# A graph layer's opening: window rows of iteration 0 from loaded columns, and group 3's picks from iteration 1

## The chip, the cores and the metric

The kernel runs on one core of a Trainium2 chip. The metric is the device time of a whole execution in microseconds, the median of several. One execution was also taken with the hardware profiler; rows of its trace are quoted below by line numbers of the kernel before.

## What is computed

A message-passing layer of a graph network on 3125 nodes with 128 features and 53,125 edges, sorted by destination, with 64 edge features each:

```python
h_src, h_dst = node_features[src], node_features[dst]
messages = silu(concat([h_src, h_dst, edge_features]) @ W1 + b1) @ W2 + b2
aggregated = segment_sum(messages, dst) / clip(count, 1)
gate = sigmoid(concat([x, aggregated]) @ Wg + bg)
transform = tanh(concat([x, aggregated]) @ Wt + bt)
updated = gate * x + (1 - gate) * transform
out = layernorm(x + layernorm(updated) * gamma + beta)
```

All in float32.

## The kernel before

**Tiling.** Edges are taken in 26 iterations of four groups (`j` = 0 to 3, written (i,j) here), a group being four tiles of 128 edges. Nodes are 25 blocks of 128. The first product is split: `x @ W1[0:128]` gives a table of source rows and `x @ W1[128:256] + b1` a table of destination rows, both made first, kept in `pst` and stored in `psrc_d` and `pdst_d`.

**One group.** `load_edges` brings the destinations (`dstb`) and the edge features (into `lhs`). ScalarE turns destinations into a one-hot over a window of 64 nodes (`onehot_T`, L631 and L634). SP loads the window's 64 rows of `pdst_d` into `win` (L453); above them in `win` are the weights of the edge features, so that one product per tile, `pre_products` (L822), makes the destination part and the edge part. The source part comes in two ways. GpSimd gathers rows of `psrc_d` by index, one instruction per tile (L515), and VectorE adds them (`add_rows`, L1208, "row sum"). Or, for the last tile of groups 1 and 3 (`PICKED`), TensorE picks the rows: VectorE compares a row of source numbers with all node numbers (`pick_sources`, L1217, five instructions), and 75 bf16 products of 25 one-hot blocks with three bf16 parts of the source table add them in PSUM (L839, as 36 in `open_picks` and 39 later). Then ScalarE's SiLU (L668), aggregation by a one-hot product (`agg_products`, L879), a copy of the sums (`keep_sums`, L648), a product that shifts them to the window (L888), and VectorE's add to the node sums (`add_window`, L1230). GpSimd gathers (i+1,j) once the row sum of (i,j) is done. Three iterations later a block of nodes goes through gate and norm.

**Picking** begins in iteration 2 (`OPENING`). It needs the three parts: part 0 is a ScalarE copy of the table (L710), the rest is VectorE's difference (L1337), part 1 a copy of that (L715), part 2 again a difference (L1257). It also needs a row of sources: VectorE writes `src16` from a TensorE transpose, SP stores it as `src16_d` and loads one row per iteration into `srcb` (`load_sources`, L431), and ScalarE puts it in PSUM (`keep_sources`, L660).

**Opening.** Iteration 0 doesn't use the tables for sources: GpSimd gathers rows of `x` (L496), TensorE turns them (`turn_rows`, L850), VectorE copies them to `h` (L1330), TensorE multiplies with `w1s` (`first_rows`, L859) and adds the window part (`first_products`, L867), which waits for `win` and so for the stored `pdst_d`.

**Order of work.** Each engine runs its list in the order in which the code is written; nothing reorders it. SP's list in the opening is: loads, six stores of the tables (L421), the store of `src16` (L424), a wait for that store's end (L465), then the branch, the windows of iteration 0, and per group edges and windows of iteration 1. `body(i)` in every engine's section gives the order of an iteration, by j. What TensorE does in iteration i at step j is: aggregation of the group before, products two groups ahead, the shift, the second 39 picks of the next group, the first 36 of the one after it. `fold` (L780, L781) is two small weight products in iteration 1.

## Time and profile before

| what | us |
|---|---|
| median of 3 runs (494.45 to 497.37) | 496.56 |
| the profiled execution, its own time | 495.05 |
| its span, from the first to the last instruction | 493.1 |
| TensorE busy | 457.9 (93%) |
| VectorE busy | 392.4 (80%) |
| GpSimd busy | 356.8 (72%) |
| ScalarE busy | 305.5 (62%) |
| mean granted clock of TensorE | 0.984 |

The span is what the rows tell of; about 2 us of the execution's own time lie around it. TensorE's shares in 40 slices of 12.3 us are 5, 7, 6, 8 in tenths in the first four, then 9 in all but the last three: the opening is the first four slices. Waits, semaphores and the issue of DMAs count as idle, but for GpSimd's gathers, whose preparation is work of the engine.

### The profile page before, as it was taken

The page shows a single profiled execution, that of the slowest core. Times are in us where ns is not written, and L with a number is a line of the kernel's source. Part 1 is how long each engine was busy: PE and PEld are TensorE (multiplying, and loading weights), DVE is VectorE, ACT ScalarE, POOL GpSimd, SP SyncE. Part 2 cuts the span into 40 slices and gives each one's busy share as a digit, 9 for nine tenths or more (in the row PEclk, how much of TensorE's full clock was granted, in tenths as well). Part 3 has the DMA queues.
Part 4 walks back from the last instruction along what each step waited for, and adds up shares of the span by engine and source line. Part 5 has one row for each costly group of instructions (what it writes and reads, how often), then busy time and mean ns, then how long its engine had stood idle before and what let it go on. Part 6 is the DMA issues. An engine that isn't in the chain of part 4 may idle for free.

```text
span 493.1 us, 18816 instructions
## 1 busy us (share of the span) xinstructions
PE 457.9 (93%) x5756; PEld 410.1 (83%) x5757; DVE 392.4 (80%) x1267; ACT 305.5 (62%) x829; POOL 356.8 (72%) x381
## 2 busy tenths in 40 slices
PE   5768799999999999999999999999999999999860
PEld 5766699898998889989899989998988998898730
DVE  8873666978888888888878888888888888888675
ACT  2546866657666666665766666665666666656630
POOL 5775777777777777777777777777777777777731
PEclk9998999999999999999999999999999999999995
DMA  7975544545455455454455545545454554545410
GB/s 219 308 203 145 162 125 119 150 117 146 134 139 132 120 141 144 125 148 124 141 130 138 134 119 150 136 127 148 125 135 130 140 145 112 163 116 140 125 38 17
DMA packets 60841, 67.94 MB, mean 138 GB/s; under 512 B 13334, under 2 KB 40813, under 8 KB 60813
## 3 DMA queue, kind: packets, MB, share of 16 engines
q1 hardware_dynamic: 43565, 39.91, 28.6%
q0 software_dynamic: 11840, 24.27, 19.6%
q10 hardware_dynamic: 5408, 3.42, 2.5%
q8 instruction: 13, 0.21, 0.2%
q14 instruction: 15, 0.12, 0.1%
HBM read 62.66 MB, written 4.89 MB: 137 GB/s over the span
## 4 chain that ended last, share of the span: by engine, by line
PE 84%; DMA 4%; DVE 3%; SPq 3%; issue 2%; POOL 1%; DVEq 0%; ACT 0%; POOLq 0%
PE pre L839 38%; PE pre L822 21%; PE pagg L879 12%; PE pagg L888 3%; PE pnx L794 3%; PE pagg L882 3%; PE pna L812 2%; DMA w1d<-in_W 2%; POOL gath L515 1%; DMA src_d<-src 1%; PE pre L762 1%; SPq L411 1%; PE pnx L801 1%; SPq L421 1%; DMA win<-pdst_d 1%
## 5 line engine op out<-in xcount | busy, mean ns | idle before, releaser
L515 POOL DMA_INDIRECT gath<-psrc_d,idx x354 | 336.9, 952 | 111.8 <-issue 104.3
L839 PE MATMUL pre<-parts,pick 128*128 128x128 bf16 x3450 | 207.6, 219 | 0.0
L839 PEld LDWEIGHTS pre<-parts,pick 128*128 128x128 bf16 x3450 | 201.3, 99 | 3.1
L668 ACT ACTIVATE h<-pre 128x512 f32<-128x512 f32 x104 | 61.6, 593 | 93.8 <-DVE pre L1208 71.5
L822 PE MATMUL pre<-win,lhs 128*128 128x128 f32 x800 | 116.4, 289 | 1.9 <-issue 1.1
L1217 DVE TENSOR_TENSOR pick<-pna,node_ids 128x640 bf16<-128x640 uint16 x230 | 99.8, 484 | 5.1 <-ACT pna L660 2.5
L822 PEld LDWEIGHTS pre<-win,lhs 128*128 128x128 f32 x800 | 97.6, 192 | 7.2 <-issue 1.9
L879 PE MATMUL pagg<-h,onehot 128*64 128x128 f32 x832 | 68.9, 286 | 6.4 <-issue 4.0
L631 ACT ACTIVATE lhs<-dstb,base_col 64x512 f32<-64x512 int32 x104 | 73.4, 705 | 1.9 <-DMA lhs<-in_efT 1.2
L1208 DVE TENSOR_TENSOR pre<-pre,gath 128x512 f32<-128x512 f32 x100 | 63.3, 633 | 13.3 <-issue 7.4
L634 ACT ACTIVATE lhs<-lhs 64x512 f32<-64x512 f32 x104 | 65.2, 627 | 3.3
L879 PEld LDWEIGHTS pagg<-h,onehot 128*64 128x64 f32 x832 | 43.8, 137 | 17.8 <-issue 5.3
L648 ACT ACTIVATE sums<-pagg 128x128 f32<-128x128 f32 x104 | 28.4, 273 | 47.4 <-PE pagg L882 34.7
L1201 DVE TENSOR_TENSOR onehot<-iota_f,rel 128x256 f32<-128x256 f32 x104 | 43.9, 422 | 13.5 <-issue 9.3
L1230 DVE TENSOR_TENSOR aggcnt<-aggcnt,pagg 128x128 f32 x104 | 29.4, 283 | 17.5 <-PE pagg L888 16.6
L888 PE MATMUL pagg<-pair,sums 128*128 128x64 f32 x208 | 35.2, 251 | 1.1 <-ACT sums L648 1.1
L888 PEld LDWEIGHTS pagg<-pair,sums 128*128 128x128 f32 x208 | 31.9, 193 | 1.5 <-ACT sums L648 1.4
L882 PEld LDWEIGHTS pagg<-ident,cnt_use 64*128 64x128 f16 x104 | 9.7, 93 | 18.0 <-issue 18.0
L671 ACT ACTIVATE cnt_use<-cnt_win 64x1 f16<-64x1 f32 x104 | 21.1, 203 | 2.5
L496 POOL DMA_INDIRECT gath<-in_x,src_i x16 | 16.2, 1013 | 7.3 <-issue 4.6
L640 ACT ACTIVATE idx<-src_i 128x4 int32 (+1 forms) x96 | 19.4, 202 | 2.8 <-issue 1.0
L882 PE MATMUL pagg<-ident,cnt_use 64*128 64x64 f16 x104 | 20.9, 201 | 0.0
(150 smaller groups left out, 380.6 us busy)
## 6 DMA issues: line engine op xcount, KB each, us to landing
dstb<-in_dst_flat SPq DMA_DIRECT2D x100, 128.0 KB
lhs<-in_efT SPq DMA_DIRECT2D x100, 128.0 KB
gath<-psrc_d,idx POOLq DMA_INDIRECT x354
win<-pdst_d SPq DMA_DIRECT2D x104, 32.0 KB
xT_blk<-in_xT SPq DMA_DIRECT2D x25, 64.0 KB, 2.1
x_all<-in_x SPq DMA_DIRECT2D x25, 64.0 KB, 2.2
xT_all<-in_xT SPq DMA_DIRECT2D x6, 256.0 KB, 7.5
srcb<-src_d SPq DMA_DIRECT2D x23, 64.0 KB
```

Source lines behind the costliest of these rows:

```text
L515: nc.gpsimd.indirect_dma_start(out=gath[:, j, c, :], out_offset=None, in_=psrc_d, in_offset=bass.IndirectOffsetOnAxis(ap=idx[:, j, c:c + 1 ...
L631: nc.scalar.activation(edge_rows(i)[DE:P, j, :], dstb[DE:P, j, :], ACT.Abs, bias=base_col[DE:P, bass.ds(i * NG + j, 1)]).then_inc(away_rea ...
L634: nc.scalar.activation(edge_rows(i)[DE:P, j, :], edge_rows(i)[DE:P, j, :], ACT.Relu, bias=1.0, scale=-1.0, accum_out=cnt_win[DE:P, j:j + 1 ...
L668: nc.scalar.activation(h[:, j, :, :], pre[j][:, :].rearrange("p (c f) -> p c f", f=D), ACT.Silu).then_inc(h_ready, 1)
L822: mm = nc.tensor.matmul(pre[j][:, c * D:(c + 1) * D], lhsT=lhs[:, j, c * P:(c + 1) * P], rhs=win[:, j, :], start=True, stop=not (c == PC a ...
L839: mm = nc.tensor.matmul(pre[j][:, PC * D:(PC + 1) * D], lhsT=pick[PICKED.index(j)][:, b, :], rhs=parts[:, k, b, :], start=False, stop=(b = ...
L879: nc.tensor.matmul(pagg[j % SUMS][half_of:half_of + WIN, 0:D], lhsT=onehot[:, j, c, :], rhs=h[:, j, c, :], start=(c < 2), stop=(c >= 2))
L882: nc.tensor.matmul(pagg[j % SUMS][:, D + WIN:D + 2 * WIN], lhsT=cnt_use[DE:P, j:j + 1].to_broadcast([WIN, P]), rhs=ident16[DE:P, DE:P], st ...
L888: nc.tensor.matmul(pagg[j % SUMS][:, D:D + WIN], lhsT=sums[j % SUMS][:, :], rhs=pair[:, :], start=True, stop=True).then_inc(shift_done, 1)
L1201: nc.vector.tensor_tensor(onehot[:, j, :, :], i0, r0, ALU.is_equal).then_inc(oh_ready, 1)
L1208: nc.vector.tensor_tensor(z, z, gath[:, j, 0:gathers(i, j), :], ALU.add).then_inc(sum_done, 1)
L1217: pk = nc.vector.tensor_tensor(pick[q][:, b0:b0 + SPAN, :], row.rearrange("p (a e) -> p a e", a=1) .to_broadcast([P, SPAN, P]), node_ids[: ...
```

## The change

- Iteration 0's window rows: SP loads, for each group, 64 columns of the transposed x from the window's first node (`xw`); TensorE multiplies them with `w1d` (`first_columns`, ahead of chunk 12 of the tables); VectorE adds b1 and writes `win` (waits `xw_mm`). SP loads no window from `pdst_d` for iteration 0.
- Opening order: ScalarE clears `aggcnt` first and issues iteration 0's edge loads after the fourth load of x has landed, makes the four one-hots before the flag is read; VectorE copies two chunks before its preparation, and the first turned rows between the tables; TensorE turns group 0's rows ahead of chunk 5, then goes group by group through rows, turn and window products; VectorE makes the four one-hots of iteration 0 at once and splits the rest in two.
- Parts 1 and 2 are made later: part 1 in ScalarE's iteration 0, step 3, part 2 in VectorE's iteration 1, step 1.
- Group 3 is picked from iteration 1 on, group 1 from 2 as before (`OPENS`).

```diff
@@ -31,10 +31,15 @@
 AHEAD = 2
-OPENING = 2
+OPENS = {1: 2, 3: 1}
+OPENING = min(OPENS.values())
...
 FEW = 2
+EDGES_AT = 3
+SOON = 2
+TURN_AT = 5
+XW_AT = 12
@@ -411,6 +424,10 @@
             sp.dma_start(b1_bc[:, :], b1.to_broadcast([P, D])).then_inc(b1_in, 16)
+            sp.wait_ge(base_in, 16)
+            for j in range(NG):
+                base = load_base(sp, 0, j)
+                sp.dma_start(xw[:, j, :], xT[:, bass.ds(base, WIN)]).then_inc(xw_in, 16)
@@ -440,15 +457,16 @@
             def body(i):
+                if first(i):
+                    return
                 for j in range(NG):
-                    if not first(i):
-                        sp.wait_ge(pre_done[j], i)
-                    if j == 0 and is_picked(i, PICKED[0]):
+                    sp.wait_ge(pre_done[j], i)
+                    if j == 0 and is_picked(i, PICKED[-1]):
                         load_sources(i)
                     base = load_base(sp, i, j)
-                    if not first(i) and not (isinstance(i, int) and i == 1 and j < AHEAD):
+                    if not (isinstance(i, int) and i == 1 and j < AHEAD):
                         load_edges(sp, i, j)
-                    if first(i) and j == 0:
+                    if isinstance(i, int) and i == 1 and j == 0:
@@ -566,11 +584,12 @@
                                  ACT.Copy).then_inc(idx_ready, 1)
-            for j in range(NG):
-                load_edges(act, 0, j)
...
                                  ACT.Copy, scale=0.0).then_inc(zero_ready, 1)
+            act.wait_ge(xT_in[EDGES_AT], 16)
+            for j in range(NG):
+                load_edges(act, 0, j)
@@ -656,7 +672,8 @@
                     for q in range(NQ):
-                        act.wait_ge(pick_ready[q], i - OPENING)
+                        if not (isinstance(i, int) and i <= OPENS[PICKED[q]]):
+                            act.wait_ge(pick_ready[q], i - OPENS[PICKED[q]])
@@ -688,14 +705,18 @@
                         stage_tanh(*in_turn(closed(i, 1)))
-                    if j == 1 and near(i, j, NG) and is_picked(*near(i, j, NG)):
+                    if j == 1 and near(i, CLOSE, NG) and is_picked(*near(i, CLOSE, NG)):
                         keep_sources(near(i, j, NG)[0])
                     silu(i, j)
+                    if first(i) and j < NG - 1:
+                        onehot_T(1, j)
                     if first(i) and j == NG - 1:
                         next_idx(1, 0)
+                        act.wait_ge(rest_ready, 2)
+                        nc.scalar.activation(parts[:, 1, :, :], rest, ACT.Copy).then_inc(part_ready[1], 1)
                     if j == 0 and closed(i, 1) is not None:
                         stage_xg(*in_turn(closed(i, 1)))
-                    if j > 0 and near(i, j, 3) and not first(near(i, j, 3)[0]):
+                    if j > 0 and not first(i) and near(i, j, 3):
@@ -705,14 +726,15 @@
                         place_bias()
+            act.wait_ge(prep, BASE_COL)
+            for j in range(NG):
+                onehot_T(0, j)
+            act.wait_ge(flag_ready, 1)
+            bad_v = act.value_load(flag[0:1, 0:1], min_val=0, max_val=3 * P)
...
                 nc.scalar.activation(parts[:, 0, :, :], pst[:, 0, :, :], ACT.Copy).then_inc(part_ready[0], 1)
-                for j in range(NG):
-                    onehot_T(0, j)
                 load_weights()
-                act.wait_ge(rest_ready, 1)
-                nc.scalar.activation(parts[:, 1, :, :], rest, ACT.Copy).then_inc(part_ready[1], 1)
@@ -748,6 +770,28 @@
         def _(pe):
+            def turn_rows(j):
...
+            def first_columns():
+                pe.wait_ge(flag_ready, 1)
+                pe.wait_ge(src16_ready, 1)
+                pe.wait_ge(xw_in, 16 * NG)
+                for j in range(NG):
+                    mm = nc.tensor.matmul(pxw[DE:P, j * D:(j + 1) * D], lhsT=xw[:, j, :], rhs=w1d[:, :],
+                                          start=True, stop=True)
+                mm.then_inc(xw_mm, 1)
@@ -758,6 +802,10 @@
                         pe.wait_ge(*((psrc_sb, m + 1) if m < NCH else (pdst_sb, m - NCH + 1)))
+                    if n == TURN_AT:
+                        turn_rows(0)
+                    if n == XW_AT:
+                        first_columns()
@@ -826,10 +874,10 @@
             def open_picks(i, j):
-                if isinstance(i, int) and i == OPENING:
+                if isinstance(i, int) and i <= 2:
                     for k in range(PIECES):
                         pe.wait_ge(part_ready[k], 1)
-                pe.wait_ge(pick_ready[PICKED.index(j)], i - (OPENING - 1))
+                pe.wait_ge(pick_ready[PICKED.index(j)], i - (OPENS[j] - 1))
@@ -861,7 +899,8 @@
             def first_products(j):
-                pe.wait_ge(window_in[j], 16)
+                pe.wait_ge(xw_ready, 1)
+                pe.wait_ge(win_in, 16)
@@ -925,14 +964,11 @@
                 pe.wait_ge(pair_ready, 1)
+                pe.wait_ge(pdst_sb, NCH)
                 for j in range(NG):
-                    turn_rows(j)
-                    if j == 1:
-                        pe.wait_ge(pdst_sb, NCH)
-                    if j > 0:
-                        first_rows(j - 1)
-                first_rows(NG - 1)
-                for j in range(NG):
+                    first_rows(j)
+                    if j < NG - 1:
+                        turn_rows(j + 1)
@@ -1004,7 +1040,27 @@
                 nc.vector.memset(cblk[s][EACH:EACH + PIECES, :], 1.0).then_inc(prep, 1)
-            dve.wait_ge(tab_in, 48)
+            def keep_chunk(n):
...
+            def rows_back(j):
+                dve.wait_ge(turn_done, j + 1)
...
+            for n in range(SOON):
+                keep_chunk(n)
+            dve.wait_ge(base_in, 16)
+            dve.wait_ge(tab_in, 32)
@@ -1027,21 +1083,20 @@
             nc.vector.tensor_reduce(bad[:, 3:4], bad[:, 0:3], AX.X, ALU.add).then_inc(bad_ready, 1)
...
+            for n in range(SOON, NCH):
+                keep_chunk(n)
+            dve.wait_ge(bad_mm, 1)
+            nc.vector.tensor_copy(flag[:, :], pflag[0:1, 0:1]).then_inc(flag_ready, 1)
+            nc.vector.tensor_scalar(src16[:, :], pflag[0:ITERS, P:(1 + NQ) * P], float(AWAY), None,
+                                    ALU.add).then_inc(src16_ready, 1)
+            rows_back(0)
+            dve.wait_ge(b1_in, 16)
+            for n in range(NCH, 2 * NCH):
+                keep_chunk(n)
+            dve.wait_ge(xw_mm, 1)
+            nc.vector.tensor_tensor(win[DE:P, :, :], pxw[DE:P, 0:NG * D].rearrange("p (j f) -> p j f", f=D),
+                                    b1_bc[DE:P, :].rearrange("p (a f) -> p a f", a=1).to_broadcast([WIN, NG, D]),
+                                    ALU.add).then_inc(xw_ready, 1)
@@ -1248,9 +1303,9 @@
                         base = load_base(dve, *back)
-                    if near(i, j, 1) and j < CLOSE:
+                    if near(i, j, 1) and j < CLOSE and not first(i):
                         prepare(*near(i, j, 1))
-                    if first(i) and j == 0:
+                    if isinstance(i, int) and i == 1 and j == 1:
@@ -1323,20 +1378,23 @@
             with dve.If(bad_v == 0):
-                prepare(0, 0)
+                def take_rest(lo, hi):
+                    for b0 in range(lo, hi, FEW):
...
+                    last.then_inc(rest_ready, 1)
+                rows_back(1)
                 for j in range(NG):
...
+                    prepare(0, j)
+                rows_back(2)
+                dve.wait_ge(part_ready[0], 1)
+                dve.wait_ge(tab_mm, 2 * NCH)
+                take_rest(0, NB // 2)
+                rows_back(3)
+                take_rest(NB // 2, NB)
```

**Place 1: ScalarE, iteration 0.** `h` is the SiLU of a group, `lhs` the one-hot of the next iteration's group, `sums` the copy of sums, `pna<-srcb` the row of sources. Before, from part 1 on:

```order
L715 ACTIVATE parts<-xT_all 128x3200 [waits rest_ready]
L668 ACTIVATE h<-pre 128x512 [waits pre_done0]
L671 ACTIVATE cnt_use<-cnt_win 64x1 [waits ohT_ready]
L648 ACTIVATE sums<-pagg 128x128 [waits agg_done]
L668 ACTIVATE h<-pre 128x512 [waits pre_done1]
L671 ACTIVATE cnt_use<-cnt_win 64x1 [waits ohT_ready]
L631 ACTIVATE lhs<-dstb,base_col 64x512 [waits edges_in0]
L634 ACTIVATE lhs,cnt_win<-lhs 64x512 [waits away_ready]
L648 ACTIVATE sums<-pagg 128x128 [waits agg_done]
```

And with the change, from the same SiLU on:

```order
L685 ACTIVATE h<-pre 128x512 [waits pre_done0]
L688 ACTIVATE cnt_use<-cnt_win 64x1 [waits ohT_ready]
L647 ACTIVATE lhs<-dstb,base_col 64x512 [waits edges_in0]
L650 ACTIVATE lhs,cnt_win<-lhs 64x512 [waits away_ready]
L664 ACTIVATE sums<-pagg 128x128 [waits agg_done]
L677 ACTIVATE pna<-srcb 128x128 [waits rowsT_ready,srcb_in]
L685 ACTIVATE h<-pre 128x512 [waits pre_done1]
L688 ACTIVATE cnt_use<-cnt_win 64x1 [waits ohT_ready]
L647 ACTIVATE lhs<-dstb,base_col 64x512 [waits edges_in1]
```

The one-hot of (1,0), with its wait for `edges_in0`, now stands behind the first SiLU, where before it stood behind the second; the row of sources (`srcb_in`) stands ahead of the second; part 1 is gone from the front.

**Place 2: ScalarE, the end of iteration 0 and the start of iteration 1.** Before:

```order
L668 ACTIVATE h<-pre 128x512 [waits pre_done3]
L671 ACTIVATE cnt_use<-cnt_win 64x1 [waits ohT_ready]
L640 ACTIVATE idx<-src_i 128x4 [waits gath_in0]
L631 ACTIVATE lhs<-dstb,base_col 64x512 [waits edges_in2]
L634 ACTIVATE lhs,cnt_win<-lhs 64x512 [waits away_ready]
L589 ACTIVATE wx<-wx 128x128 [waits wgt_in]
L589 ACTIVATE wa<-wa 128x128
L589 ACTIVATE vec<-vec 1x128
L648 ACTIVATE sums<-pagg 128x128 [waits shift_done,agg_done]
```

With the change:

```order
L685 ACTIVATE h<-pre 128x512 [waits pre_done3]
L688 ACTIVATE cnt_use<-cnt_win 64x1 [waits ohT_ready]
L656 ACTIVATE idx<-src_i 128x4 [waits gath_in0]
L716 ACTIVATE parts<-xT_all 128x3200 [waits rest_ready]
L608 ACTIVATE wx<-wx 128x128 [waits wgt_in]
L608 ACTIVATE wa<-wa 128x128
L608 ACTIVATE vec<-vec 1x128
L664 ACTIVATE sums<-pagg 128x128 [waits shift_done,agg_done]
```

Part 1 (`parts<-xT_all`) now stands between the last SiLU of iteration 0 and the copy of its sums; a one-hot moved from ahead of the halvings (L589, now L608) to the step before.

**Place 3: VectorE and TensorE, iteration 1.** VectorE, `aggcnt` being the window add and `pre<-pre,gath` the row sum. Before:

```order
L1208 TENSOR_TENSOR pre<-pre,gath 128x512 [waits gath_in1,pre_done1]
L388 TENSOR_LOAD base_i
L388 ISA x2
L1201 TENSOR_TENSOR onehot<-iota_f,rel 128x256 [waits agg_done]
L1217 TENSOR_TENSOR pick<-pna,node_ids 128x640 [waits srcb_kept]
L1217 TENSOR_TENSOR pick<-pna,node_ids 128x640
L1230 ISA [waits added,shift_done]
L1230 TENSOR_TENSOR aggcnt<-aggcnt,pagg 128x2x64
L1217 TENSOR_TENSOR pick<-pna,node_ids 128x640 [waits srcb_kept]
L1217 TENSOR_TENSOR pick<-pna,node_ids 128x640 x2
```

With the change:

```order
L1263 TENSOR_TENSOR pre<-pre,gath 128x512 [waits gath_in1,pre_done1]
L401 TENSOR_LOAD base_i
L401 ISA x2
L1256 TENSOR_TENSOR onehot<-iota_f,rel 128x256 [waits agg_done]
L1312 TENSOR_TENSOR parts<-xT_all,parts 128x256 [waits part_ready1]
L1312 TENSOR_TENSOR parts<-xT_all,parts 128x256 x11
L1312 TENSOR_TENSOR parts<-xT_all,parts 128x128
L1272 TENSOR_TENSOR pick<-pna,node_ids 128x640 [waits srcb_kept]
L1272 TENSOR_TENSOR pick<-pna,node_ids 128x640
L1285 ISA [waits added,shift_done]
L1285 TENSOR_TENSOR aggcnt<-aggcnt,pagg 128x2x64
L1272 TENSOR_TENSOR pick<-pna,node_ids 128x640 [waits srcb_kept]
```

Part 2 (`parts<-xT_all,parts`, 13 instructions) stands ahead of the pick comparisons, a window add and, some rows on, the row sum of (1,2). TensorE before, behind the products of (1,3):

```order
L822 MATMUL pre<-win,lhs 128x128 [waits h_ready,ohT_ready,window_in3]
L822 MATMUL pre<-win,lhs 128x128 x3
L888 MATMUL pagg<-pair,sums 128x64 [waits sums_kept]
L879 MATMUL pagg<-h,onehot 64x128 [waits added,h_ready,oh_ready]
L879 MATMUL pagg<-h,onehot 64x128 x3
L882 MATMUL pagg<-ident,cnt_use 128x64 [waits cnt_kept]
L822 MATMUL pre<-win,lhs 128x128 [waits h_ready,ohT_ready,window_in0]
```

With the change, from the same products:

```order
L870 MATMUL pre<-win,lhs 128x128 [waits h_ready,ohT_ready,window_in3]
L870 MATMUL pre<-win,lhs 128x128 x3
L927 MATMUL pagg<-pair,sums 128x64 [waits sums_kept]
L887 MATMUL pre<-parts,pick 128x128 [waits part_ready2,pick_ready1,part_ready1,part_ready0]
L887 MATMUL pre<-parts,pick 128x128 x35
L918 MATMUL pagg<-h,onehot 64x128 [waits added,h_ready,oh_ready]
L918 MATMUL pagg<-h,onehot 64x128 x3
L921 MATMUL pagg<-ident,cnt_use 128x64 [waits cnt_kept]
```

The picks of (1,3) come in behind the shift, with waits for all three parts, and the aggregation of (1,1) stands behind them.

## Rows read from the trace of the kernel before

**Rows 1.** The page, busy us (share of the span), instructions of each engine.

```profile
PE 457.9 (93%) x5756; PEld 410.1 (83%) x5757; DVE 392.4 (80%) x1267; ACT 305.5 (62%) x829; POOL 356.8 (72%) x381
```

**Rows 2.** Waits, 70 to 470 us: engine line, releaser: us in total, times, longest.

```profile
POOL gath L515 <- issue: 95.8, 314, 0.3
...
DVE pre L1208 <- DMA gath<-psrc_d,idx: 0.9, 1, 0.9
```

**Rows 3.** Timeline of TensorE (PE), one iteration: start, us, what [idle before].

```profile
253.95 0.70 PE L794 MATMUL pnx<-wx,xT_blk 128*128 128x256 f32 x2
...
271.47 0.70 PE L794 MATMUL pnx<-wx,xT_blk 128*128 128x256 f32 x2
```

**Rows 4.** Timeline of GpSimd (POOL), iteration 2's and iteration 25's first gathers.

```profile
49.75 0.94 POOL L515 DMA_INDIRECT gath<-psrc_d,idx  x1 [3.54 <-DVE pre L1208]
...
453.46 0.94 POOL L515 DMA_INDIRECT gath<-psrc_d,idx  x1 [0.30 <-issue]
```

**Rows 5.** Timeline of VectorE (DVE), the opening and the end.

```profile
34.13 4.32 DVE L1257 TENSOR_TENSOR parts<-xT_all,parts 128x256 bf16<-128x256 f32 x13 [2.90 <-ACT parts L715]
...
48.29 0.69 DVE L1208 TENSOR_TENSOR pre<-pre,gath 128x512 f32<-128x512 f32 x1
...
50.36 0.69 DVE L1208 TENSOR_TENSOR pre<-pre,gath 128x512 f32<-128x512 f32 x1
...
449.21 0.70 DVE L1208 TENSOR_TENSOR pre<-pre,gath 128x512 f32<-128x512 f32 x1
...
469.75 0.70 DVE L1208 TENSOR_TENSOR pre<-pre,gath 128x512 f32<-128x512 f32 x1 [0.93 <-DMA gath<-psrc_d,idx]
```

**Rows 6.** Timeline of TensorE, 34 to 66 us.

```profile
34.75 3.44 PE L867 MATMUL pre<-win,lhs 128*128 128x128 f32 x24 [2.34 <-DMA win<-pdst_d]
...
56.90 0.59 PE L781 MATMUL pnx<-wa,b2c 128*1 128x256 f32 x2
...
59.44 2.17 PE L839 MATMUL pre<-parts,pick 128*128 128x128 bf16 x36
...
61.54 0.66 PE L879 MATMUL pagg<-h,onehot 128*64 128x128 f32 x8
...
63.43 2.34 PE L839 MATMUL pre<-parts,pick 128*128 128x128 bf16 x39
...
65.70 0.66 PE L879 MATMUL pagg<-h,onehot 128*64 128x128 f32 x8
```

**Rows 7.** The chain of waits, 0 to 75 us: start, us, what.

```profile
22.02 0.69 DVE pst L1044
...
25.54 5.31 DMA src_d<-src
...
40.11 2.51 DMA win<-pdst_d
```

**Rows 8.** Timeline of ScalarE (ACT), the opening.

```profile
31.23 2.87 ACT L715 ACTIVATE parts<-xT_all 128x3200 bf16<-128x3200 f32 x1 [4.25 <-issue]
...
35.94 0.60 ACT L668 ACTIVATE h<-pre 128x512 f32<-128x512 f32 x1 [1.84 <-PE pre L867]
...
46.08 0.59 ACT L668 ACTIVATE h<-pre 128x512 f32<-128x512 f32 x1
...
49.25 0.25 ACT L648 ACTIVATE sums<-pagg 128x128 f32<-128x128 f32 x1
```

**Rows 9.** Timelines of SP and of ScalarE: loads issued, and one that was waited for.

```profile
32.60 4.20 SPq L453 DMA_DIRECT2D win<-pdst_d  x4
...
460.47 0.60 SPq L385 DMA_DIRECT2D lhs<-in_efT  x1
...
464.16 0.72 ACT L631 ACTIVATE lhs<-dstb,base_col 64x512 f32<-64x512 int32 x1 [1.21 <-DMA lhs<-in_efT]
```

**Rows 10.** Busy time of each engine in 42 to 48 us, and PEclk.

```profile
core 0: us, PE busy (x) PEld busy (x) DVE busy (x) ACT busy (x) POOL busy (x), PEclk, DMA share, GB/s
42.00:48.00 6.00, 5.25 (x38) 4.58 (x37) 0.91 (x4) 5.00 (x14) 3.30 (x4) 0.72 0.48 147
```

76 lines of the change are left out of this document (35 added, 41 removed).

## The prediction

> **What bounds the kernel now.** I read the busy shares first [rows 1]: TensorE is busy for 93% of the span, GpSimd for 72%, and GpSimd's figure hides that it is full too. So the second view is who waits for what between 70 and 470 us [rows 2]. GpSimd waits 95.8 us there, in 314 pieces of at most 0.3 us, which is only its step from one gather to the next. VectorE waited for a gather once, for 0.9 us. Two engines are full, so the question is which one holds the other back. Third view, the timelines of one steady iteration [rows 3]: TensorE goes from one node product to the next in 271.47 - 253.95 = 17.52 us with no idle time. GpSimd issues 14 gathers an iteration, and each is 0.94 us and 0.30 us of step [rows 4], 1.25 us with the rounding, so 17.5 us. It is a tie in rate, so the order of arrival decides. At iteration 24 group 0 the gathers of one iteration before the one that starts at 453.46 began at about 453.46 - 17.5 = 436.0, four of them had landed by about 443.3 (4 x 1.25 and some 2.3 us for the transfer), and the sum that reads them runs at 449.21 [rows 5]: they wait 6 us for TensorE and VectorE. The other way round, the sum ends at 449.91, GpSimd can go on some 0.8 us later (sum of (1,0) ending 48.98, gather at 49.75, [rows 4, 5]) and takes that buffer up at 453.46, 2.8 us after it could. So TensorE is the bound, with GpSimd 2 to 3 us from it. Whatever happens in the opening reaches the end through one number: **when TensorE gets to the aggregation of iteration 1 group 3, today 61.54 us** [rows 6]. From 58.3 us on it hardly stops until 464.
>
> At the end TensorE isn't alone: VectorE sat 0.93 us before the third sum of the last iteration until its gather landed (469.75, [rows 5]). If TensorE comes late, this 0.93 us is given back first.
>
> **The opening now.** The chain of waits [rows 7] runs through the loads, TensorE's table, VectorE's last copy (22.02), SP's stores, the small store of the picked sources (25.54, 5.31 us, landed 30.9) and the window loads, so the products of iteration 0 start at 34.75 [rows 6]. While this goes on ScalarE and VectorE make the second and third bf16 parts of the source table, 2.87 us at 31.23 [rows 8] and 4.32 us at 34.13 [rows 5], at a time when nobody waits for either.
>
> **The change, part by part.**
>
> *Iteration 0's window rows.* Four loads of xT columns are put on SP ahead of the store at 14.88; SP is empty there, and at the 1.2 us a piece of the four window loads (4.20 us in all, [rows 9]) they end near 13 us. Four products, 1.1 us, and one copy of 0.7 us are added, as for a chunk of the table. VectorE copies two of the table's banks before its preparation instead of after it; the preparation ends 1.2 us later, and TensorE's second half, which today starts at 16.36, can start about 15.1. So with one load product group, one turn of gathered rows and one copy more in between, the last table copy is still near 22.4 (22.02 and 0.69 us today, [rows 7]). Cost zero, hidden by this earlier start. If that cover were gone the price is 1.1 + 0.7 = 1.8 us. The first products then don't wait for the store and its reload: rows, turn, products by group, about 3 us each from 22.5, so they end near 33.3 instead of 39.6. **This is the whole gain: 6.3 us on TensorE.** The eight edge loads of iteration 0 on ScalarE's queue start about 5 us later, near 9, and take 6.6 us to issue as today; they must be in by 25 us, and I take 22 to 24. ScalarE's ten weight loads (the 4.25 us before 31.23, [rows 8]) now stand ahead of the first SiLU, which runs near 30 instead of 35.94.
>
> *What is late next.* SP still waits for the small store (30.9) before it issues the edges of iteration 1. I let it issue as it does (0.6 us a load, [rows 9]): edges of groups 0 and 1 in 2.5 us from 31.9, then the row of sources at 34.5, windows at 35.8 and 37.0, edges of group 2 from 38.0 with the second load at 38.7. An edge load lands 3.7 us after its issue (460.47 to 464.16, [rows 9]). ScalarE's new order puts the one-hot of (1,0) behind the first SiLU and the picked sources ahead of the second. So: edges (1,0) at 32.5 + 3.7 = 36.2, one-hot 1.4 us, sums and sources, SiLU (0,1) at 38.1; one-hot (1,1), SiLU (0,2) at 40.6; edges (1,2) at 38.7 + 3.7 = 42.4, one-hot, and **SiLU (0,3) at 44.0, against 46.08 [rows 8]**. Of 6.3 us, 2.1 are left.
>
> *The parts.* They are moved from a dead time onto this chain. Today 3.17 us lie between the start of SiLU (0,3) and the copy of its sums at 49.25, 1.45 of them a one-hot that now goes behind; with the second part (2.87) in its place it is 4.6, so the sums are copied at 48.6. TensorE's shift, VectorE's window add and the start of the row sum of (1,1) follow in 1.1 us (49.25 to 50.36 today), then the sum and a one-hot (1.0 us): the third part runs from 50.7 to 55.0 (4.32 us).
>
> *The picks of (1,3).* They add 36 + 39 products, 2.10 + 2.27 = 4.4 us of TensorE by the distance of the starts around those of (2,1) today (59.44 to 61.54, 63.43 to 65.70, [rows 6]). The first of them need the third part, so TensorE stands from about 52.5 to 55.1. Then come, in its order and by the same starts: 36 picks 2.10, aggregation, products and shift (61.54 to 63.43, 1.89), 39 picks 2.27, the fold (two times 0.55), again 1.89, and 36 picks of (2,1) 2.10, together 11.35: **aggregation of (1,3) at 66.4, against 61.54: 4.9 us late.** The five further pick comparisons of VectorE fall in iteration 0 where VectorE waits for ScalarE.
>
> *What GpSimd gets.* One gather less (1.25 us) and an earlier release of (2,0): sum of (1,0) near 47.0, so 47.8 instead of 49.75. It then waits 2.3 us for the sum of (1,2), which stands behind the third part, and for the sum of (2,0) again: 2.7 us late from there on. Being not the bound, it neither pays nor costs.
>
> Sum: 4.9 late less 0.93 given back = **4.0 us slower**. On the profiled execution (495.05 us, span 493.1) this is 499.0; the median of the runs is 496.56, 1.5 above, so 500.6 us. Bounds of what the trace doesn't show: the landing of the edges between 2.5 (the window load at 40.11, [rows 7]) and 3.7 us, minus 1.2; the small store one microsecond either way; the sources' row, of which half may be hidden.
>
> **A rule against the change.** The granted clock fell once in the opening [rows 10]: the mean of 42 to 48 us, 0.72, is 3.4 us at 0.50, that is 1.2 GHz, after several short waits. The idle stretch of 2.34 us ahead of 34.75 [rows 6] didn't lower it at once. In the changed kernel TensorE has some 7 us of work between 33 and 50 us. The Trainium skill, "TensorE: Matmul & The Clock Gate", section "HAM oscillation — how this bites in real kernels", describes short bursts between waits, where each burst starts again at half clock. By that rule the 11.3 us after 55.1 would start at half clock; by the rows here it may or may not.
>
> **The rivals.**
> 1. *Half clock on resuming.* If the clock is down at 55, a low stretch like today's 3.4 us would lie over the picks and cost half of itself, 1.7 us. For it: longer waits than now. Against it: the idle stretch without effect. Total + 5.7: 502.3.
> 2. *The transfers land early.* If the small store and edges come 2 to 3 us sooner, because the DMA queues are emptier after 15 us, the third part ends near 52.5 and the whole chain with it: 4.0 - 2.5 = +1.5, 498.1. For it: the edges no longer run beside the table's loads. Against it: the same bytes have to pass, and the small store stands behind 1.6 MB of table.
> 3. *GpSimd is the real bound (other side).* It never waits from 49.75 to the last gather [rows 2, 4], so if TensorE's back-to-back products hide slack, GpSimd's start 1.95 us earlier and its missing gather decide: -1.95 to -3.2, 493.4 to 494.6 us. It decides only if TensorE reaches the aggregation of (1,3) before about 60.6. Against it: 36 picks in 2.10 us with no gap leave no slack to be seen, and gathers wait 6 us for their reader.
> 4. *The early start doesn't happen:* the edges moved behind xT land after 26 us and hold the first one-hots and the first part. Then SiLU (0,0) isn't at 30 and everything behind it slips: +6 or more, 502.6.
>
> **How the numbers follow.** Forecast 0.50, rival 1 0.16, rival 2 0.16, rival 3 0.11, rival 4 0.07. About 0.5% (2.5 us) is what a measurement of this kernel can tell from no change. Of the forecast's 0.50, with its bounds of -1.7 and +1, 0.40 lies over +2.5 us; with rivals 1 and 4 slower is 0.63; the rest of it and rival 2 give same 0.26; rival 3 gives faster 0.11. The range goes from 495.4 (rival 2 with transfers 5 us early) to 504.0 (rival 1 or 4 with 1.5 us on top), which leaves out rival 3 and the far ends.
>
> **What would show it.** Right if: products of iteration 0 end near 33, the second SiLU waits for an edge or source load, the third part runs near 51 to 55 with TensorE idle before the first picks, the aggregation of (1,3) is at 65 to 68, GpSimd waits once or twice more after 50 us, and VectorE doesn't wait for the third gather of the last iteration. Wrong if that aggregation is before 62, or if it is late and the end is not.

## The result, and the profile after

The changed kernel takes **499.75 us** (median of 18 runs, 497.89 to 502.62), beside 496.78 us for the kernel before (18 runs, 494.22 to 499.01): ratio 1.0070, 95% interval 1.0054 to 1.0087. Slower, by 2.7 to 4.3 us. The profiled executions took 498.24 and 495.05 us, spans 496.1 and 493.1; each is 1.5 to 1.7 us below its kernel's median. All ratios below are against runs of the kernel before on the same chip.

The page of the changed kernel, parts 1 and 4 (busy time, and the chain that ended last), against [rows 1]:

```profile
PE 463.1 (93%) x5840; PEld 416.2 (84%) x5840; DVE 395.2 (80%) x1273; ACT 305.8 (62%) x830; POOL 355.8 (72%) x380
...
PE 86%; DVE 4%; DMA 3%; issue 2%; SPq 2%; ACT 2%; DVEq 0%; POOL 0%; POOLq 0%; ACTq 0%
```

TensorE works 5.2 us more, most of it the new picks. (Of its busy shares before, the fifth slice, 49 to 62 us, is at 7 tenths and not 9: the opening reaches into it.) The timeline of TensorE, 14 to 67 us (start, us, what, idle before and its releaser), against [rows 6]:

```profile
14.31 1.13 PE L781 MATMUL pnx<-ident,gath 128*128 128x128 f32 x8 [1.77 <-DVE bad L1082]
...
17.06 2.05 PE L810 MATMUL pre<-w1d,xT_all 128*128 128x128 f32 x16
...
21.72 1.09 PE L791 MATMUL pagg<-w1d,xw 128*64 128x128 f32 x8
...
34.55 1.06 PE L906 MATMUL pre<-win,lhs 128*128 128x128 f32 x8
...
48.49 0.43 PE L927 MATMUL pagg<-pair,sums 128*128 128x64 f32 x2 [2.05 <-ACT sums L664]
50.65 1.12 PE L918 MATMUL pagg<-h,onehot 128*64 128x128 f32 x8 [1.73 <-DVE onehot L1256]
...
54.76 2.17 PE L887 MATMUL pre<-parts,pick 128*128 128x128 bf16 x36 [0.55 <-DVE parts L1312]
...
58.75 2.34 PE L887 MATMUL pre<-parts,pick 128*128 128x128 bf16 x39
...
66.02 0.66 PE L918 MATMUL pagg<-h,onehot 128*64 128x128 f32 x8
```

The products of iteration 0 end at 35.6 instead of 39.6, and 30 us later TensorE stands at the aggregation of (1,3) at 66.02 instead of 61.54: 4.48 us late. What lies between is on ScalarE, 30 to 49 us, against [rows 8], and on VectorE, against [rows 5]:

```profile
30.05 0.60 ACT L685 ACTIVATE h<-pre 128x512 f32<-128x512 f32 x1 [4.63 <-issue]
...
36.17 0.72 ACT L647 ACTIVATE lhs<-dstb,base_col 64x512 f32<-64x512 int32 x1 [5.29 <-DMA lhs<-in_efT]
...
42.21 0.72 ACT L647 ACTIVATE lhs<-dstb,base_col 64x512 f32<-64x512 int32 x1 [0.86 <-DMA lhs<-in_efT]
...
43.87 0.59 ACT L685 ACTIVATE h<-pre 128x512 f32<-128x512 f32 x1
...
44.83 2.85 ACT L716 ACTIVATE parts<-xT_all 128x3200 bf16<-128x3200 f32 x1
...
48.19 0.25 ACT L664 ACTIVATE sums<-pagg 128x128 f32<-128x128 f32 x1
```

```profile
50.20 4.31 DVE L1312 TENSOR_TENSOR parts<-xT_all,parts 128x256 bf16<-128x256 f32 x13
...
472.87 0.69 DVE L1263 TENSOR_TENSOR pre<-pre,gath 128x512 f32<-128x512 f32 x1
```

The first SiLU is 5.9 us earlier than before. Then ScalarE stands for 5.29 us before the one-hot of (1,0), whose edges SP issues only after the small store of sources, and the last SiLU of iteration 0 has 2.2 us left of the gain. Part 1 and then part 2 follow on this chain, and the first picks wait for part 2. In the last iteration the third row sum has no wait for a gather; it is 3.12 us later than at [rows 5] (472.87, 469.75). GpSimd's waits, 44 to 70 us, against [rows 4]:

```profile
47.80 0.94 POOL L533 DMA_INDIRECT gath<-psrc_d,idx  x1 [3.07 <-DVE pre L1263]
...
58.08 0.94 POOL L533 DMA_INDIRECT gath<-psrc_d,idx  x1 [1.46 <-issue]
...
69.62 0.94 POOL L533 DMA_INDIRECT gath<-psrc_d,idx  x1 [3.11 <-DVE pre L1263]
```

And the clock, by windows (us, then busy time of each engine with its instructions, then PEclk), against [rows 10]:

```profile
38.00:44.00 6.00, 5.52 (x38) 4.69 (x38) 1.47 (x4) 4.98 (x14) 4.47 (x6) 0.72 0.55 147
44.00:50.00 6.00, 2.78 (x24) 2.13 (x22) 3.69 (x10) 5.87 (x12) 2.61 (x3) 1.00 0.49 131
50.00:56.00 6.00, 4.80 (x42) 4.32 (x43) 6.00 (x19) 3.65 (x11) 4.48 (x5) 0.72 0.39 117
56.00:62.00 6.00, 6.00 (x79) 4.94 (x76) 2.72 (x7) 2.50 (x7) 3.63 (x5) 1.00 0.17 46
```

Twice the clock was at 1.2 GHz, for 3.4 us each (the mean of 0.72 over 6 us). The second time it lay over the aggregation of (1,0), 1.12 us where 0.66 is usual, and over the products behind it, and it was over when the picks began: 36 of them took 2.17 us, as at full clock. These picks waited 0.55 us for part 2 at 54.76, so this low stretch hardly delayed them.

### The profile page after: what moved, and what is told of

Same layout as the page of the kernel before. It is cut to its first block, busy times and chain, and to the rows that moved or that the text cites. A ratio compares the mean times of both kernels' runs of the same rounds, so it can differ in the third digit from the quotient of the medians.

```text
span 496.1 us, 19018 instructions
## 1 busy us (share of the span) xinstructions
PE 463.1 (93%) x5840; PEld 416.2 (84%) x5840; DVE 395.2 (80%) x1273; ACT 305.8 (62%) x830; POOL 355.8 (72%) x380
## 4 chain that ended last, share of the span: by engine, by line
PE 86%; DVE 4%; DMA 3%; issue 2%; SPq 2%; ACT 2%; DVEq 0%; POOL 0%; POOLq 0%; ACTq 0%
PE pre L887 40%; PE pre L870 20%; PE pagg L918 11%; PE pagg L927 3%; PE pnx L842 3%; PE pagg L921 3%; PE pna L860 2%; PE pre L810 2%; DMA lhs<-in_efT 1%; DMA src_d<-src 1%; DMA xT_all<-in_xT 1%; DVE parts L1312 1%; ACT parts L716 1%; PE pnx L849 1%; SPq L396 0%
## 5 line engine op out<-in xcount | busy, mean ns | idle before, releaser
L887 PE MATMUL pre<-parts,pick 128*128 128x128 bf16 x3525 | 212.1, 219 | 0.6 <-DVE parts L1312 0.6
L887 PEld LDWEIGHTS pre<-parts,pick 128*128 128x128 bf16 x3525 | 205.6, 99 | 3.8 <-issue 0.7
L1272 DVE TENSOR_TENSOR pick<-pna,node_ids 128x640 bf16<-128x640 uint16 x235 | 101.9, 484 | 3.9 <-ACT pna L677 0.9
```

The costliest lines, as they stand in the source:

```text
L887: mm = nc.tensor.matmul(pre[j][:, PC * D:(PC + 1) * D], lhsT=pick[PICKED.index(j)][:, b, :], rhs=parts[:, k, b, :], start=False, stop=(b = ...
L1272: pk = nc.vector.tensor_tensor(pick[q][:, b0:b0 + SPAN, :], row.rearrange("p (a e) -> p a e", a=1) .to_broadcast([P, SPAN, P]), node_ids[: ...
```

## The experiments

Eleven kernels, each timed in five rounds, with 12 executions each (6 for e5 and e9, 5 for e11). e1 to e4 ran on one chip, e5 to e8 on a second, e9 to e11 on a third; differences between chips are differences of ratios. "Window change" stands for everything in the diff but the parts and the picks.

| kernel | ratio (95% interval) | aggregation of (1,3) | third sum of last iteration [wait for gather] | span |
|---|---|---|---|---|
| before | 1 | 61.54 | 469.75 [0.93] | 493.1 |
| changed | 1.0070 (1.0054 to 1.0087) | 66.02 | 472.87 [none] | 496.1 |
| e1 no early picks | 0.9960 (0.9940 to 0.9981) | 64.45 | 471.16 [1.11] | 494.0 |
| e2 parts early | 1.0010 (0.9991 to 1.0028) | 63.84 | 471.46 [0.65] | 494.3 |
| e3 edges early | 1.0047 (1.0023 to 1.0072) | 66.18 | 472.81 [none] | 496.0 |
| e4 both | 0.9971 (0.9954 to 0.9988) | 61.21 | 468.98 [0.69] | 492.7 |
| e5 both, no early picks | 0.9923 (0.9899 to 0.9947) | 57.91 | 466.59 [3.31] | 491.1 |
| e6 edges early, waits filled | 1.0006 (0.9979 to 1.0033) | 65.93 | 472.94 [none] | 496.2 |
| e7 parts early, no early picks | 0.9963 (0.9945 to 0.9982) | 62.02 | 471.90 [3.83] | 496.6 |
| e8 changed kernel again | 1.0045 (1.0029 to 1.0061) | 67.10 | 474.71 [0.66] | 498.4 |
| e9 before, TensorE late | 1.0093 (1.0073 to 1.0114) | 66.06 | 474.86 [none] | 499.4 |
| e10 before, GpSimd late | 1.0024 (0.9993 to 1.0056) | 63.22 | 475.62 [2.27] | 497.9 |
| e11 as e5, TensorE late | 0.9918 (0.9901 to 0.9936) | 59.90 | 466.63 [1.11] | 490.7 |

The profile is one execution, the ratio many: where they differ by more than a microsecond (e1, e7, e10) the ratio is the verdict, and the profile says where in that execution the time went. The profiled execution of e7 was the slowest of its twelve.

**e1: without the early picks.**

```diff
-OPENS = {1: 2, 3: 1}
+OPENS = {1: 2, 3: 2}
```

> The changed kernel with one part undone: group 3 is picked from iteration 2 on. My theory: the 75 products of (1,3) cost TensorE 4.4 us, but the third part, at 50.2 to 54.5 on VectorE, still stands ahead of the row sum of (1,2), so the aggregation of (1,3) comes at about 62.0 (today 66.0, before the change 61.5). That is level with the kernel before: ratio 0.998 to 1.002. Rival 'GpSimd is the bound': its gathers of (2,0) start at 49.1 instead of 47.8, and the time is no better than the changed kernel's, ratio 1.007 or more. Rival 'the picks are the whole price and the opening's 6 us count in full': ratio 0.99 or less.

Measured 0.9960. Against the changed kernel that is 1.0070 - 0.9960 = 1.1%, 5.5 us (4.2 us against its second timing, e8), where the prediction had put 4.4. The picks are the loss; the window change with late parts is itself a gain of 1 to 3 us. That is more than either the expectation (level with the kernel before) or its reason allowed: that part 2 ahead of the row sum of (1,2) would take the gain back. In the profiled execution the clock was at 0.65 in 54 to 60 us and the edges were later, so the aggregation of (1,3) came at 64.45 and not at 62.0, and still the span is 2.1 us below the changed kernel's.

**e2: the parts early.** Part 1 goes behind the one-hot of (1,0) on ScalarE, part 2 into step 2 of iteration 0 on VectorE.

```diff
-                    if first(i) and j == NG - 1:
-                        next_idx(1, 0)
+                    if first(i) and j == 0:
                         act.wait_ge(rest_ready, 2)
                         nc.scalar.activation(parts[:, 1, :, :], rest, ACT.Copy).then_inc(part_ready[1], 1)
+                    if first(i) and j == NG - 1:
+                        next_idx(1, 0)
...
-                    if isinstance(i, int) and i == 1 and j == 1:
+                    if first(i) and j == 2:
```

> The changed kernel with the second and third part made in iteration 0 instead of on the way to the picks: ScalarE's copy behind the one-hot of (1,0), VectorE's differences ahead of the window add of (0,1). My theory: SiLU (0,3) comes 1.8 us later (45.7), but the copy of its sums 1 us earlier (47.2) and TensorE's picks of (1,3) don't wait for the third part; the aggregation of (1,3) near 64.3, so 1.7 us better than the changed kernel: ratio 1.003 to 1.004. Rival 'the parts are not on the path, only the added products are': no difference to the changed kernel, 1.006 to 1.008.

Measured 1.0010: 3.0 us won by two moved steps (1.7 us against the changed kernel's second timing, e8, with intervals that just miss each other), where 1.7 was expected. Part 1 runs at 37.73 and no longer between the last SiLU and its sums:

```profile
37.73 2.87 ACT L715 ACTIVATE parts<-xT_all 128x3200 bf16<-128x3200 f32 x1
...
46.32 0.59 ACT L685 ACTIVATE h<-pre 128x512 f32<-128x512 f32 x1
```

That SiLU is 2.45 us later than in the changed kernel, its sums are copied at the same time (48.12 and 48.19), and the picks, which no longer wait for part 2, start at 52.58 instead of 54.76. That 2.2 us is what comes through to the aggregation of (1,3) (63.84, 66.02).

**e3: the edges early.** SP issues the edges of (1,0) and (1,1) ahead of the wait for the small store.

```diff
             sp.dma_start(src16_d, src16[:, :]).then_inc(src16_out, 16)
+            for j in range(AHEAD):
+                sp.wait_ge(away_ready, j + 1)
+                load_edges(sp, 1, j)
...
-            run_iterations(sp, body, {1: early_edges})
+            run_iterations(sp, body)
```

> The changed kernel with the edge loads of (1,0) and (1,1) issued by SP behind the small store of the sources and ahead of the wait for its end, where SP stands idle from 27 to 31 us. My theory: ScalarE's wait of 5.3 us ahead of the one-hot of (1,0) shrinks to about 1, SiLU (0,3) starts near 41.3 instead of 43.9, and everything behind it 2.5 us earlier: the aggregation of (1,3) near 63.5, ratio 1.001 to 1.003. Rival 'the small store and the loads share the same queues, so the store lands later by as much': less than 1 us gained, 1.005 or more.

Measured 1.0047, 1.1 us below the first timing of the changed kernel and level with the second: taken alone the move has no gain that the timings show, where 2 to 3 us were expected. The rival's reason doesn't show either: SP is past the small store's end about 0.5 us later, not by as much as the loads take. The one-hot of (1,0) starts at 33.04, 3.1 us earlier, but then ScalarE waits 1.83 us for TensorE's aggregation, and 1.7 us are left at the last SiLU (42.19, 43.87). The picks start 1.4 us earlier than in the changed kernel (53.34, 54.76), but TensorE comes out of its waits at half clock, stays there through the picks, and is at the next aggregation no earlier (57.03, 56.86):

```profile
53.34 3.76 PE L884 MATMUL pre<-parts,pick 128*128 128x128 bf16 x36 [0.77 <-DVE parts L1309]
...
57.03 0.66 PE L915 MATMUL pagg<-h,onehot 128*64 128x128 f32 x8
...
66.18 0.66 PE L915 MATMUL pagg<-h,onehot 128*64 128x128 f32 x8
```

```profile
44.00:50.00 6.00, 2.49 (x17) 1.81 (x16) 4.04 (x12) 5.19 (x11) 3.91 (x5) 0.71 0.60 187
50.00:56.00 6.00, 5.23 (x39) 5.00 (x38) 6.00 (x18) 2.69 (x8) 4.03 (x4) 0.50 0.23 61
```

1.59 us of the 36 picks' 3.76 is clock. This is the prediction's first rival, seen in a neighbour of the changed kernel. It is also what the Trainium skill, "TensorE: Matmul & The Clock Gate", section "HAM oscillation — how this bites in real kernels", describes: short bursts between waits start again at half clock. In the Trainium skill's case the waits last 3 to 5 us; here they are of 2.05 and 1.47 us, and the burst behind them starts at half clock all the same. So it does in the first profile of the changed kernel (the aggregation of (1,0) took 1.12 us there too); only the end of the low stretch differs, ahead of the picks there and behind them here.

**e6: the same, with TensorE's waits filled** by ten products whose result nothing uses.

```diff
+            def fillers(n):
+                for _ in range(n):
+                    nc.tensor.matmul(pnx[:, 0:D], lhsT=w1s[:, :], rhs=w1d[:, :], start=True, stop=True)
...
+                    if isinstance(i, int) and i == 1 and j == 0:
+                        fillers(6)
                     if near(i, j, -1):
                         shift_sums(*near(i, j, -1))
+                    if isinstance(i, int) and i == 1 and j == 0:
+                        fillers(4)
```

> As the run with the edges early (whose picks of (1,3) took 3.76 us at the 1.2 GHz level, aggregation of (1,3) at 66.18, span 496.0), with ten further products of 0.29 us, whose result is not used, put into TensorE's waits ahead of and behind the shift of (0,3). Theory (the low clock took what the earlier edges had won): the granted clock stays at 1.00 until 54 us, the picks of (1,3) take 2.17, and the aggregation of (1,3) comes near 64.3; span 494.3, ratio 1.001 to 1.003. Rival (the clock costs nothing, since something else ends last): the picks are quicker but the aggregation of (1,2) and (1,3) stay near 62 and 66, ratio 1.004 to 1.006 as without them.

Measured 1.0006, 2.0 us below e3 (1.0047 - 1.0006 = 0.4%; their intervals overlap). Its profile shows less than that: the aggregation of (1,0), 1.12 us in the changed kernel, is at full clock (first row), but a wait of 2.07 us remained in front of the picks and the clock fell within them.

```profile
49.06 0.66 PE L915 MATMUL pagg<-h,onehot 128*64 128x128 f32 x8 [0.78 <-DVE onehot L1262]
...
53.17 2.88 PE L884 MATMUL pre<-parts,pick 128*128 128x128 bf16 x36 [2.07 <-DVE parts L1318]
```

So the fill moved the low stretch instead of removing it here, and the profiled execution doesn't account for the 2.0 us of the timings.

**e4: edges and parts early** (the edits of e2 and e3).

> Both: edges early and parts early. ScalarE's copy of the second part falls into its wait. My theory: aggregation of (1,3) near 62, ratio 0.998 to 1.000; the 4.4 us of added products then eat what the opening gives. Rival 'only the larger of the two waits counts': no better than the better one of the two alone.

Measured 0.9971, faster than the kernel before, with the new picks in it, and a little better than expected (0.998 to 1.000). Picks of (1,3) start at 49.96. Part 2 is done before they are due. The windows of TensorE show its low stretch ahead of the picks and none after:

```profile
38.00:44.00 6.00, 5.20 (x35) 4.37 (x36) 4.59 (x15) 5.82 (x17) 4.73 (x5) 0.72 0.60 162
44.00:50.00 6.00, 4.67 (x46) 4.07 (x46) 5.42 (x16) 4.66 (x17) 2.52 (x3) 1.00 0.52 156
50.00:56.00 6.00, 6.00 (x94) 5.68 (x93) 2.96 (x8) 4.12 (x12) 4.48 (x6) 1.00 0.26 73
```

Once the parts are out of the way the early edges are worth 1.0010 - 0.9971 = 1.9 us, e2 and e4 on one chip with intervals apart; e5 and e7 below say the same, 2.0 us.

**e5: both, and no early picks** (the edits of e1, e2 and e3).

> Edges of (1,0) and (1,1) ahead of the small store, parts made early, and no picks in iteration 1. Theory: TensorE's arrival at the aggregation of (1,3) sets the end; with the picks' 4.4 us gone from the 61.21 of the run with both moves it comes at 57 to 58.5, the span follows one for one, 489.5, ratio 0.990 to 0.992, and VectorE waits for the third gather of the last iteration by a microsecond or more. Rival (GpSimd becomes the bound): its list is one gather longer again and starts (2,0) near 46.5 to 48, so of the 3.5 us only 1 to 2 come through: span 491 to 492, ratio 0.994 to 0.996, and VectorE waits for gathers in several iterations between 70 and 470 us.

Measured 0.9923 (0.9899 to 0.9947), between the two theories, with an interval that reaches into both. TensorE comes 3.6 us earlier than in the kernel before (57.91), and VectorE waits for the third gather of the last iteration:

```profile
466.59 0.70 DVE L1261 TENSOR_TENSOR pre<-pre,gath 128x512 f32<-128x512 f32 x1 [3.31 <-DMA gath<-psrc_d,idx]
```

The rival expected waits in several iterations; there was this one only. It fits the counts: ahead of the last iteration 14 gathers (17.5 us) keep pace with TensorE; the last has 16 and no picks, so GpSimd falls behind just there. Without the picks the gain over e4 is 0.48%, 2.4 us, not 4.4. In the profiles 1.1 us of the difference is gone before the aggregation of (1,3) (57.91 against 61.21 is 3.3) and 0.9 us at the third sum (466.59 against 468.98 is 2.4), where the gather keeps it.

**e7: parts early, no early picks, edges as in the change** (the edits of e1 and e2).

> Parts made early and no picks in iteration 1, edges as in the changed kernel: the window change with what the kernel before did otherwise. Theory: 4.4 us off the 63.84 of the run with the parts early, so the aggregation of (1,3) near 59.5 to 60, 1.5 to 2 us before the kernel before's 61.54; ratio 0.995 to 0.997, span 491 to 492. Rival (GpSimd the bound): it starts (2,0) at 50.7, a microsecond later than before (49.75), with as many gathers to do, so the end can't come earlier: span 493 to 494.2, ratio 0.999 to 1.002, with VectorE's waits for gathers in many iterations.

Measured 0.9963, as the first theory had it, with the rival's sign on it, a wait of 3.83 us for that same gather. Against e1 (0.9960) the early parts win nothing: they count only where picks of iteration 1 wait for them. The profiled execution has TensorE standing 6.03 us and then working at 0.50, so its times up to 48 us are of little use:

```profile
41.78 0.69 PE L928 MATMUL pagg<-pair,sums 128*128 128x64 f32 x2 [6.03 <-ACT sums L664]
```

**e8: the changed kernel once more.**

> The changed kernel once more, unchanged, beside the others on this chip. Both theories: ratio 1.004 to 1.009; the profile says how much the times of the opening move between executions of one program: the copy's aggregation of (1,3) between 65.5 and 67, first one-hot of (1,0) within 0.7 us of 36.17.

Measured 1.0045: with the first timing, a loss of 1.4 to 4.3 us. The first one-hot of (1,0) is at 36.23 (36.17 before), so the transfers repeat to 0.1 us. The clock doesn't: it was at 0.51 in 50 to 56 us, and the picks paid. In this execution VectorE did wait for the third gather of the last iteration, by 0.66 us.

```profile
54.84 3.18 PE L887 MATMUL pre<-parts,pick 128*128 128x128 bf16 x36 [0.51 <-DVE parts L1312]
```

**e9: the kernel before, with TensorE late** by 17 fillers (those of e6) ahead of the fold in iteration 1.

```diff
                     if isinstance(i, int) and i == 1 and j == 2:
+                        fillers(17)
                         fold()
```

> The kernel before, with 17 further products (0.24 us each by the run with fillers, 4.1 us, result not used) on TensorE ahead of the fold in iteration 1; GpSimd's list as it was. The first theory (TensorE is the bound, 0.93 us are given back): the aggregation of (1,3) at 65.6 instead of 61.54, the end 3.1 us later, span 496.2, ratio 1.006 to 1.007. Rival (GpSimd alone sets the end): no change. Either way VectorE's wait for the third gather of the last iteration should be gone.

Measured 1.0093: 4.6 us (3.6 to 5.7) for 4.0 us of products, above the 3.1 expected. TensorE's lateness is paid in full, and the expected give-back of 0.93 us didn't show in the time, though the wait for the gather is gone. Rows of TensorE: the fillers, the aggregation of (1,3), and in the last iteration a node product at half clock, 1.22 us instead of 0.70:

```profile
57.17 4.01 PE L894 MATMUL pnx<-w1d,w1s 128*128 128x128 f32 x34
...
66.06 0.66 PE L879 MATMUL pagg<-h,onehot 128*64 128x128 f32 x8
...
477.94 1.22 PE L794 MATMUL pnx<-wx,xT_blk 128*128 128x256 f32 x2
```

**e10: the kernel before, with GpSimd late** by three further gathers.

```diff
+                    if isinstance(i, int) and i == 2 and j == 0:
+                        for c in range(3):
+                            nc.gpsimd.indirect_dma_start(
+                                out=more[:, c, :], out_offset=None, in_=psrc_d,
+                                in_offset=bass.IndirectOffsetOnAxis(ap=idx[:, j, c:c + 1], axis=0)).then_inc(more_in, 16)
```

> The kernel before, with three further gathers (1.25 us each, 3.75 us, rows not used) on GpSimd ahead of (2,0); TensorE's list as it was. The prediction's view (GpSimd 2 to 3 us behind the bound, so it neither pays nor costs): the end is 0.9 us later at most, ratio 1.000 to 1.003. The two-path theory (the last iteration has 16 gathers, and the third sum comes 420.5 us after GpSimd's start of (2,0) where that is later than TensorE's path; the kernel before is on GpSimd's path by 0.93 already): third sum of the last iteration at 469.75 + 3.75 = 473.5, VectorE waiting 4.7 us for its gather, TensorE's aggregation of (1,3) unmoved at 61.5, span 496.8, ratio 1.007 to 1.008.

Measured 1.0024, interval 0.9993 to 1.0056: of 3.75 us the kernel pays 1.2 us (-0.3 to 2.8). The two-path theory wanted all of it and falls. GpSimd has room before its lateness counts, and how much is known only roughly, 1 to 4 us by that interval. The profiled execution, one of the slower ones (499.99, median 498.41), is no witness of that room. In it the third sum is 5.87 us later than in the kernel before, after a wait of 2.27 us for its gather: GpSimd starts (2,0) at 52.35 instead of 49.75, 2.6 us late, and loses 3.3 us more on the way, its gathers being slower there (last section). TensorE lost time in the same execution, 4.6 us in two places. The first is the opening, with the clock at half:

```profile
51.57 1.12 PE L886 MATMUL pagg<-h,onehot 128*64 128x128 f32 x8 [1.70 <-DVE onehot L1208]
...
63.22 0.66 PE L886 MATMUL pagg<-h,onehot 128*64 128x128 f32 x8
```

TensorE's list is that of the kernel before here, which reached this point at 61.54 [rows 6]: 1.7 us are the clock's. The second is the steady part. From this aggregation to the second sum of the last iteration it is 408.84 us, in the kernel before 405.98, and TensorE shows next to no idle time in either. Once in an iteration it goes from the node product to the window products; first in the kernel before, then in e10:

```profile
306.49 0.70 PE L794 MATMUL pnx<-wx,xT_blk 128*128 128x256 f32 x2
...
307.23 1.15 PE L822 MATMUL pre<-win,lhs 128*128 128x128 f32 x8
```

```profile
309.60 0.70 PE L801 MATMUL pnx<-wx,xT_blk 128*128 128x256 f32 x2
...
310.53 1.15 PE L829 MATMUL pre<-win,lhs 128*128 128x128 f32 x8
```

That step is 0.74 and 0.93 us here; its mean over 70 to 465 us is 0.76 in the kernel before, 0.69 in e5, 0.80 in e9 and 0.90 in e10. Between the two stands the bias product, which waits for VectorE's `cblk`, and in e10 the second of the three instructions that make `cblk` took 0.40 us instead of 0.22. Some 22 iterations of 0.14 us are 3.1 us, about what the steady part lost. Why VectorE and GpSimd were slower there the runs don't show.

**e11: as e5, with TensorE late** by `fillers(12)` in the same place as in e9.

> The run with edges and parts early and no early picks (ratio 0.9923, VectorE waiting 3.31 us for the third gather of the last iteration), with 12 further products (2.9 us, result not used) on TensorE ahead of the fold in iteration 1. Two-path theory: TensorE's aggregation of (1,3) at 60.8 instead of 57.91, the wait down to 0.4 us, third sum still near 466.6 to 467, ratio 0.992 to 0.994. Rival (TensorE's arrival alone sets the end): the end 2.9 us later, span 494.0, ratio 0.998.

Measured 0.9918, no loss against e5. The wait for the third gather shrank from 3.31 to 1.11 us and the sum stayed (466.59, 466.63):

```profile
466.63 0.70 DVE L1267 TENSOR_TENSOR pre<-pre,gath 128x512 f32<-128x512 f32 x1 [1.11 <-DMA gath<-psrc_d,idx]
```

Where TensorE is 3 us ahead, GpSimd sets the end; in the kernel before and in the changed one TensorE's lateness does, with GpSimd close behind.

## Why the prediction came out as it did

*The bound.* Right, by e9 (TensorE's lateness is paid in full) and e10 (GpSimd's 3.75 us mostly not). Rival 3 is wrong for this change, but it names the next limit: in e5 and e11 it decides, with TensorE arriving at 57.91 and 59.90. One premise was too strong: that back-to-back products leave TensorE no slack. An iteration took 17.51 us in the kernel before, 17.48 in e5 and 17.71 in e10 without a visible gap, by short waits for VectorE's `cblk`.

*Iteration 0's window rows.* The direction was right, the cover was not. The step "TensorE's second half can start about 15.1" failed: it started at 17.06 (16.36 before), since TensorE waited 1.77 us for VectorE's preparation ahead of the turn of group 0's rows. With the new products at 21.72 the last table copies began at 23.93 instead of 22.02 [rows 7], and the products of iteration 0 ended at 35.6, not 33.3. The 1.9 us at the last copies are about the price of 1.8 us named "if that cover were gone". By the rows it cost nothing further on, because ScalarE waited for the edges until 36.17 anyway.

*What is late next.* Forecast one-hot (1,0) 36.2, SiLUs 38.1, 40.6 and 44.0; measured 36.17, 38.17, 40.53 and 43.87. Undoing this wait is worth about 2 us where the parts are early (e4 against e2), and nothing clear by itself (e3).

*The parts.* Forecast sums 48.6, part 2 from 50.7 to 55.0; measured 48.19, 50.20 to 54.5. Undoing it (e2) wins 1.7 to 3.0 us.

*The picks.* Forecast 4.4 us; e1 gives 4.2 to 5.5. Forecast aggregation of (1,3) 66.4; measured 66.02. This is the term that makes the kernel slower.

*GpSimd.* The start of (2,0), 47.8, and the two later waits (forecast 2.3 and 2.7) were measured as 47.80, 1.46 and 3.11; less the usual step of 0.30 the waits are 1.16 and 2.81, so the first was half as long as forecast.

*The end.* This term was mis-sized. Forecast 4.9 late less 0.93, together 4.0. In the two profiled executions it is 4.48 late and 3.0 in the span, so 1.5 came back: 0.93 at the third sum, as forecast, and 0.55 that the forecast didn't have, 0.43 of it ahead of that sum and 0.12 behind it. In e9 the 0.93 us came back as well, but 1.0 us more was lost in the steady part (406.97 us to the second sum instead of 405.98), and more in the last iteration, where the clock was low for a time. So what returns at the end isn't a fixed 0.93 us.

*The median.* The profiled execution of the kernel before reached the aggregation of (1,3) at 61.54, and e10's, with the same list, at 63.22. The forecast added a full 4.0 us to a median whose executions may have lost part of this already; that may be why 3.0 us were measured between the medians and 4.0 forecast. It isn't shown, since only one execution of each run is profiled.

*The clock.* Rival 1 wasn't what the first profiled execution did (the clock was low from about 50.6 us and back at 54.76), and was what the second did (3.18 us for the picks). It moved the aggregation of (1,3) of one program by 1.1 us between two executions (66.02, 67.10).

## What to carry to other kernels

An opening stage that is finished earlier is worth only what the next late input allows: here 5.9 us at the first SiLU became 2.2 at the fourth, because an in-order queue issued the next loads behind an unrelated store. Work that sat in a dead time (two conversions of 2.9 and 4.3 us) should be moved to the new dead time, not onto the new chain: moving it there turned the change from 0.5 to 0.7% slower to 0.1%, and with the loads moved too to 0.3% faster than before. And extra work for the bound engine in exchange for less on another pays only where that other one sets the end: here the early picks cost 2.4 us even at best (e4 against e5), and the version without them, 0.8% below the kernel before, is the fastest. An engine that shows no idle time can still wait: compare the distance of the same two starts from run to run.

## What the runs showed of the hardware

The level of TensorE's clock in an opening with waits is not repeated between executions of one program, though its transfers are (36.17 and 36.23 us): the same 36 picks took 2.17 us in one and 3.18 in another. Indirect gathers have a pace of their own, 0.94 us and 0.30 us of step: where GpSimd hardly waits, it is 420.00 us from the first gather of iteration 2 to the third sum of the last iteration in the kernel before, 420.72 in e2, 420.87 in e4, 419.62 in e5, 420.81 in e7 and 420.21 in e11. In e10, where it didn't wait either, it was 423.3 us, and 198 gathers of 170 to 420 us had a mean of 0.960 instead of 0.945 us; why they were longer there stays open. VectorE's second `cblk` instruction was longer in the same stretch (0.40 us instead of 0.22); whether one reason made both longer isn't shown.
